# Two-layer graph network: the second layer with edge products in two 64-partition halves, 2 and 1 pulled tiles in turn, scalar compares, and one bank for the MLP

**Trace summary.** The page is one execution under the profiler, slowest core; times in us unless marked ns, Lnnn a source line. Parts: engine busy times, 40 slices in busy tenths (PEclk is TensorE's granted clock), DMA queues, the critical chain, the costliest instruction groups (busy, mean ns, idle before and its releaser), DMA issues.

```text
span 748.7 us, 12433 instructions
## 1 busy us (share of the span) xinstructions
PE 610.2 (81%) x4413; PEld 490.8 (66%) x4413; DVE 497.7 (66%) x795; ACT 239.7 (32%) x506; POOL 515.4 (69%) x541
## 2 busy tenths in 40 slices
PE   0059889787878539999899999998999989898954
PEld 0048778686767527788676767776667768676743
DVE  7868777787887435777677556667655676666223
ACT  3477767585867321111111111111111111111112
POOL 8477777777771067777777777777777777777740
PEclk9999989999999859999899999998989989989655
DMA  5411121121220012332232222232322222322212
GB/s 144 93 34 40 41 54 38 41 53 41 54 50 9 9 41 62 69 72 60 62 70 62 62 61 61 61 65 60 69 61 60 61 62 61 70 62 61 47 24 65
DMA packets 40850, 42.48 MB, mean 57 GB/s; under 512 B 23791, under 2 KB 30547, under 8 KB 40795
## 3 DMA queue, kind: packets, MB, share of 16 engines
q0 software_dynamic: 16704, 25.69, 17.2%
q1 hardware_dynamic: 15692, 11.62, 6.0%
q10 hardware_dynamic: 8399, 4.47, 2.3%
HBM read 38.14 MB, written 3.60 MB: 56 GB/s over the span
## 4 chain that ended last, share of the span: by engine, by line
POOL 46%; issue 17%; DVE 15%; PE 14%; ACT 2%; DVEq 1%; DMA 1%; POOLq 0%; SPq 0%; ACTq 0%
POOL rows L483 46%; DVE onehot_space L629 7%; PE psum L1332 5%; PE psum L1272 3%; PE psum L1318 2%; DVE lo_onehot L629 1%; PE psum L1341 1%; DVE dense_sum L724 1%; PE psum L1281 1%; DVE x_mid L829 1%; PE psum L1411 1%; PE psum L1205 1%; DVE h2T_space L703 1%; DVE sums L698 1%; DVE block_stats L502 1%
## 5 line engine op out<-in xcount | busy, mean ns | idle before, releaser
L483 POOL DMA_INDIRECT rows<-feature_table,src_idx x366 | 346.1, 946 | 147.8 <-issue 110.9
L434 POOL DMA_INDIRECT rows<-feature_table,src_idx x156 | 153.0, 981 | 57.0 <-issue 56.7
L1233 PE MATMUL psum<-h_parts,onehot_space 125*128 125x288 bf16 x1250 | 192.0, 320 | 0.0
L1233 PEld LDWEIGHTS psum<-h_parts,onehot_space 125*128 125x128 f16 x1250 | 131.7, 109 | 67.4 <-issue 22.5
L1103 ACT ACTIVATE message<-message 128x480 f32<-128x480 f32 x104 | 54.2, 523 | 377.1 <-DVE message L666 375.6
L679 DVE TENSOR_TENSOR onehot_space<-pulled_src,psum 125x3200 f16<-125x3200 int32 x50 | 173.8, 3478 | 0.0
L666 DVE TENSOR_TENSOR message<-rows,psum 128x480 f32<-128x480 f32 x104 | 48.0, 503 | 147.9 <-DMA rows<-feature_table,src_idx 126.8
L1332 PE MATMUL psum<-h_parts_space,countsT 125*120 125x291 bf16 x650 | 106.9, 297 | 0.6 <-DVE sums L698 0.6
L1238 PE MATMUL psum<-w_edge_wide,edges 33*128 33x96 f32 x732 | 95.7, 281 | 0.0
L1238 PEld LDWEIGHTS psum<-w_edge_wide,edges 33*128 33x128 f32 x732 | 87.1, 191 | 13.1 <-issue 13.1
L1216 PE MATMUL psum<-onehot,message 128*96 128x76 f32 x832 | 86.0, 259 | 9.7 <-ACT message L1103 9.6
(11 more groups left out here) (109 smaller groups left out, 408.0 us busy)
## 6 DMA issues: line engine op xcount, KB each, us to landing
rows<-feature_table,src_idx POOLq DMA_INDIRECT x522, 2.5
edges<-edge_attr SPq DMA_DIRECT2D x52, 128.0 KB, 2.4
pulled_src<-pulled_sources ACTq DMA_DIRECT2D x52, 62.5 KB
feature_table<-h SPq DMA_DIRECT2D x6, 210.0 KB
x_sb<-x SPq DMA_DIRECT2D x3, 210.0 KB
out<-x_mid SPq DMA_DIRECT2D x3, 210.0 KB
feature_table<-h SPq DMA_DIRECT2D x4, 126.0 KB
feature_table<-h SPq DMA_DIRECT2D x2, 168.0 KB
```

Source lines behind the costliest of these rows:

```text
L434: nc.gpsimd.indirect_dma_start(out=rows[:, u % SLOTS, j, 0:FEAT], out_offset=None, in_=tables[0], in_offset=bass.IndirectOffsetOnAxis(ap=s ...
L483: nc.gpsimd.indirect_dma_start(out=rows[:, k, j, 0:FEAT], out_offset=None, in_=tables[1], in_offset=bass.IndirectOffsetOnAxis(ap=src_idx[: ...
L1233: nc.tensor.matmul(pulled_rows, pull_onehot[:, k % 2, b, :], h1_parts[:, b].rearrange("s i f -> s (i f)"), start=False, stop=(b == BLOCKS ...
```

**Timings so far.**

| | before |
|---|---|
| median of 3 runs | 750.82 us (749.96 to 750.88) |
| profiled execution: its time / its span | 750.54 us / 748.7 us |
| PE busy | 610.2 us (81%) |
| PE weight loads busy | 490.8 us (66%) |
| DVE (VectorE) busy | 497.7 us (66%) |
| ACT (ScalarE) busy | 239.7 us (32%) |
| POOL (GpSimd) busy | 515.4 us (69%) |
| mean granted TensorE clock, 300 to 340 us / 500 to 700 us | 1.00 / 0.89 |

**Reference program.**

```python
h = jnp.maximum(_layernorm(x, axis=-1), 0.0)
x = x + layer0(h)            # mean over the edges of h[src], then W; plus h @ B
h = jnp.maximum(_layernorm(x, axis=-1), 0.0)
x = x + layer1(h)

def layer1(x):               # here x is h
    msg = jax.nn.relu(x[src] + edge_attr @ We + be)
    aggr = jax.ops.segment_sum(msg, dst, num_segments=x.shape[0])
    h = x + aggr
    h = jax.nn.relu(h @ W1 + b1) @ W2 + b2
    mean = jnp.mean(h, axis=0); var = jnp.mean(jnp.square(h - mean), axis=0)
    return jax.nn.relu((h - mean) * jax.lax.rsqrt(var + BN_EPS) * gamma + beta)
```

**Modification.** Pulled tiles: 2 in every even group and 1 in every odd one, so that two groups gather 13 tiles; this holds to the end. The one-hots are made for two groups at a time (three tiles, 384 edges) by 25 `tensor_scalar` compares, one per block of nodes, from sources that are centred and cast to fp16. Each of their two buffers now shares its SBUF with layer 0's one-hots, counts and sums. Edge attributes lie in two halves, at partitions 0 and 64, with the weights at both places; the products of the two halves alternate, and there is one pair of PSUM banks (1 and 2) for the gathered tiles, not two. The pulled rows get PSUM banks of their own, and their edge product is added as the last of their accumulation. Part of the transposes of layer 1's `h` moves into layer 0's steps, the rest into the first four groups. The MLP of chunks 0 to 4 goes half by half through one bank, one part per group; the last chunk's uses four banks. The loops over rounds are unrolled.

```diff
-PULLED = TILES_PER_GROUP - 1
-LAST_PULLED = 1
+PULLED = (2, 1)
+PULLED_BANKS = ((3, 4), (6,))
+BATCH = sum(PULLED)
+EDGE_ROWS = (0, TILE // 2)
+FIRST_BLOCKS = 13
...
-                    for j in range(PULLED if is_pulled(k, r == ROUNDS - 1) else TILES_PER_GROUP):
+                    for j in range(gathered_tiles(group)):
...
-            def make_pull_onehot(r, k):
-                dve.wait_ge(pulled_src_loaded[k], (r + 1) * 16)
-                shape = [PARTS, BLOCKS, TILE]
-                nc.vector.tensor_tensor(
-                    pull_onehot[:, k % 2],
-                    pulled_src[:, k, :].rearrange("p (o e) -> p o e", o=1).to_broadcast(shape),
-                    own_nodes_ps.rearrange("p (b o) -> p b o", o=1).to_broadcast(shape),
-                    ALU.is_equal).then_inc(pull_onehots, 1)
+            def centre_sources(batch):
+                dve.wait_ge(pulled_src_loaded[batch % 2], (batch // 2 + 1) * 16)
+                nc.vector.tensor_scalar(centred_src[:, batch % 2], pulled_src[:, batch % 2], -float(CENTRE), None,
+                                        ALU.add).then_inc(sources_centred, 1)
+            def pull_onehots_of(batch, blocks):
+                if blocks.start == 0:
+                    centre_sources(batch)
+                    dve.wait_ge(sources_centred, batch + 1)
+                    if batch > 1:
+                        dve.wait_ge(pulled, BATCH * (batch - 1))
+                    if batch == 0:
+                        dve.wait_ge(counted, PAIRS * PERIODS)
+                for b in blocks:
+                    last = nc.vector.tensor_scalar(pull_onehot[batch % 2][:, b], centred_src[:, batch % 2],
+                                                   own_centred[0:PARTS, b:b + 1], None, ALU.is_equal)
+                if blocks.stop == BLOCKS:
+                    last.then_inc(pull_onehots, 1)
...
                 if u == PERIODS - 1:
+                    pull_onehots_of(0, range(FIRST_BLOCKS))
                     reduce_unit(u)
                     add_dense(u)
+                    pull_onehots_of(0, range(FIRST_BLOCKS, BLOCKS))
...
+                batch = (group + 4) // 2
+                if batch < N_BATCHES:
+                    pull_onehots_of(batch, range(FIRST_BLOCKS, BLOCKS) if group % 2 else range(FIRST_BLOCKS))
                 dve.wait_ge(scattered[1], group + 1)
...
-            def edge_products(r, k, pulled, general):
-                pe.wait_ge(edges_loaded[k % EDGE_SLOTS], (r * (SLOTS // EDGE_SLOTS) + k // EDGE_SLOTS + 1) * 16)
-                parity = 0 if general else k % 2
-                if pulled:
-                    pe.wait_ge(pull_onehots, r * SLOTS + k + 1)
-                    pulled_rows = pulled_ps[parity].rearrange("e i f -> e (i f)")
-                    nc.tensor.matmul(pulled_rows, edges[:, k % EDGE_SLOTS, PULLED * TILE:], w_edge_wide[:],
-                                     start=True, stop=False)
+            def pull_rows(group):
+                batch = group // 2
+                pe.wait_ge(pull_onehots, batch + 1)
+                if group > 1:
+                    pe.wait_ge(summed, 2 * (group - 1))
+                for i, bank in enumerate(PULLED_BANKS[group % 2]):
+                    tile = i + PULLED[0] * (group % 2)
                     for b in range(BLOCKS):
...
+            def edge_products(slot, loads, tiles):
+                pe.wait_ge(edges_loaded[slot], loads * 32)
+                for j in range(HALF_GROUP):
+                    for half, row in enumerate(EDGE_ROWS):
+                        tile = half * HALF_GROUP + j
...
+                        last = nc.tensor.matmul(products, edges[row:row + EDGE_FEAT + 1, slot, j * TILE:(j + 1) * TILE],
+                                                w_edge_sb[row:row + EDGE_FEAT + 1], start=(tile < tiles), stop=True)
...
+            def group_edge_products(group):
+                if group > 0:
+                    pe.wait_ge(summed, 2 * group)
+                edge_products(group % EDGE_SLOTS, group // EDGE_SLOTS + 1, gathered_tiles(group))
...
+            def message_group(group):
+                if group + 1 < N_GROUPS:
+                    pull_rows(group + 1)
+                    group_edge_products(group + 1)
+                scatter_messages(*divmod(group, SLOTS), general=False)
+                if group < len(LATE_TURNED):
...
+                    transpose_h(1, *LATE_TURNED[group], MLP_BANK)
+                if mlp_part(group):
+                    mlp_in_one_bank(*mlp_part(group))
```

More of the change, by code:

```diff
@@ L83 @@
     AUX_LAST[CHUNK_PERIODS[c]].append(("neigh", c))
+EARLY_TURNED = [c for c in range(N_CHUNKS) if CHUNK_PERIODS[c] + 3 < PERIODS]
+for c in EARLY_TURNED:
+    for half in range(2):
+        AUX_LAST[CHUNK_PERIODS[c] + 2 + half].append(("turned1", c, half))
+LATE_TURNED = [(c, half) for c in range(len(EARLY_TURNED), N_CHUNKS) for half in range(2)]
 AUX_USES = [use for u in range(PERIODS) for use in AUX_FIRST[u] + AUX_LAST[u]] + [("neigh", N_CHUNKS - 1)]
@@ L86 @@
                     ] + [("neigh", c) for c in range(N_CHUNKS)]
-assert sorted(map(str, AUX_USES)) == sorted(map(str, GENERAL_AUX_USES))
+assert sorted(str(use) for use in AUX_USES if use[0] != "turned1") == sorted(map(str, GENERAL_AUX_USES))
 assert all(AUX_USES.index(("self", c)) < AUX_USES.index(("neigh", c)) for c in range(N_CHUNKS))
+assert all(AUX_USES.index(("self", c)) < AUX_USES.index(("turned1", c, 0)) for c in EARLY_TURNED)
 def chunks_with_neigh_at(step):
@@ L108, in chunk_blocks, with gathered_tiles, mlp_part @@
     return slice(CHUNKS[c].start, CHUNKS[c].stop)
[L111 to L124, removed]
+def gathered_tiles(group):
+    return TILES_PER_GROUP - PULLED[group % 2]
+def mlp_part(group):
+    r, k = divmod(group, SLOTS)
+    return (CHUNK_COMPLETE.index(r), k) if r in CHUNK_COMPLETE else None
 def chunk_nodes(c):
@@ L180, in gnn_two_layers @@
         h_rest = h2T_space[0:PARTS, 0:BLOCKS * FEAT].rearrange("p (b f) -> p b f", f=FEAT)
-        sums = [sb(f"sums{layer}", [ROW, N_NODES + UNIT_WINDOW]) for layer in range(2)]
+        SUMS_COLUMNS = N_NODES + UNIT_WINDOW
+        BATCH_COLUMNS = BLOCKS * BATCH_EDGES
+        COUNTS_COLUMNS = 2 * BLOCKS * SLOTS_OF_UNIT
+        shared = sb("shared", [TILE, max(2 * BATCH_COLUMNS, BATCH_COLUMNS + COUNTS_COLUMNS + 2 * SUMS_COLUMNS)], fp16)
+        first_sums = BATCH_COLUMNS + COUNTS_COLUMNS
+        sums = [shared[0:ROW, first_sums:first_sums + 2 * SUMS_COLUMNS].bitcast(fp32),
+                sb("sums1", [FEAT, SUMS_COLUMNS])[:]]
         src_idx = sb("src_idx", [TILE, N_TILES + SLOTS * TILES_PER_GROUP], i32)
@@ L256, in gnn_two_layers @@
         wide_ps = psum[0:1, 0, N_TILES:N_TILES + 4]
[L257 to L262, removed]
+        edge_ps = [psum[:, 1 + half, 0:HALF_GROUP * FEAT].rearrange("p (t f) -> p t f", f=FEAT) for half in range(2)]
         def node_ps(bank, c, width):
@@ L280, in gnn_two_layers @@
         RESULT_BANK = 2
-        mm1_banks, mm2_banks = (5, 6), (5, 6)
-        TRANSPOSE_BANKS = (3, 5, 4, 1)
+        MLP_BANK = 5
+        LAST_MM1_BANKS, LAST_MM2_BANKS = (1, 2), (3, 4)
         numbers_ps = psum[:, 7, 0:KEYS]
-        own_nodes_ps = psum[0:PARTS, 7, KEYS:KEYS + BLOCKS]
-        def transposed_ps(layer, c, half):
-            return half_ps(AUX if layer == 0 else TRANSPOSE_BANKS[(2 * c + half) % 4], c, half)
         x_loaded = [sem(f"x_loaded{c}") for c in range(N_CHUNKS)]
@@ L316, in gnn_two_layers @@
         table_written = [sem(f"table_written{layer}") for layer in range(2)]
-        transposed = sem("transposed")
-        hT_copied = sem("hT_copied")
+        transposed = [sem(f"transposed{layer}") for layer in range(2)]
+        hT_copied = [sem(f"hT_copied{layer}") for layer in range(2)]
         self_done = sem("self_done")
@@ L371, in _, with load_edges @@
         def _(sp):
+            def load_edges(group):
+                slot = group % EDGE_SLOTS
+                for half, row in enumerate(EDGE_ROWS):
+                    sp.dma_start(edges[row:row + EDGE_FEAT, slot, :], edge_attr[group, half]
+                                 ).then_inc(edges_loaded[slot], 16)
             for c in range(N_CHUNKS):
@@ L386, in _ @@
                     for k in range(EDGE_SLOTS):
[L387 to L394, removed]
+                        load_edges(k)
+            for group in range(EDGE_SLOTS, N_GROUPS):
+                sp.wait_ge(edge_terms, 2 * (group - EDGE_SLOTS + 1))
+                load_edges(group)
             for c in range(N_CHUNKS):
@@ L408, in _ @@
             pool.wait_ge(gate_passed[1], 1)
-            nc.gpsimd.memset(edges[EDGE_FEAT:, :, :], 1.0).then_inc(sums_cleared, 1)
+            for row in EDGE_ROWS:
+                last = nc.gpsimd.memset(edges[row + EDGE_FEAT:row + EDGE_FEAT + 1, :, :], 1.0)
+            last.then_inc(sums_cleared, 1)
             for layer in range(2):
                 pool.wait_ge(sums_cleared, layer + 1)
```

(182 more changed lines are left out.)

215 lines of the change are left out of this document (83 added, 132 removed).

**Effect.** Change in run time: -2.5%.

The changed kernel took 732.66 us (median of four runs, 728.13 to 733.90) against 750.76 us before; the ratio is 0.975, with a 95% interval of 0.9708 to 0.9792.

A forecast was written before the change was run, and what follows sets the result against it. The prediction took GpSimd's gathers to bound the kernel where the change acts, with TensorE nearly level. Its terms, 750.8 - 35 + 6 + 5 - 1 + 5, gave 731 us; it forecast 730 us, 8 times in 10 between 714 and 760.

The forecast's parts named there:

- GpSimd bounds layer 1, and 28 gathers less are 35 us: Layer 1: GpSimd's gathers, 1.25 us apiece, hardly ever wait; going from 366 to 338 saves 35 us.
- TensorE comes out nearly level, 6 us for stretches in which it is the later one: Layer 1: TensorE needs 14.9 to 17.0 us per two groups against 16.2 us of gathers; 6 us added.
- The compares hold up some gathers, since they read and write only SBUF, 5 us: Layer 1: gathers starting under one of 650 VectorE compares take 1.20 us instead of 0.95; 5 us added.
- The way to end slower that I named: Layer 1: compares hold up nearly every gather, 338 at 1.50 us, time near 806 us; slower had chance 0.20.
- Layer 0 pays 5 us: Layer 0: twelve compares in its tail and the moved transposes in its full steps add 5 us.
- The tail gives back 1 us: After layer 1's last gather: the tail becomes about 1 us shorter.
- The compares fit into VectorE's time: Layer 1: compares for two groups take 10.4 us on VectorE at the old one-hot's 1.09 ns per column, which fits.

**Why the prediction was right in its sum and wrong in some of its terms.**

The kernel went from 750.76 us to 732.66 us because layer 1 issues 338 gathers instead of 366 and GpSimd, which issues them one after another at 1.249 us each, sets the pace of that layer: 28 x 1.249 us = 35.0 us less. With one tile pulled in every group (364 gathers) and all else of the change kept, the kernel took 758.43 us. In the profiled executions about half of the 35 us is given back: 14.2 us by longer gathers and 7.7 us by a later start of layer 1's gathers, less 3.4 us after the last of them.

- **GpSimd bounds layer 1, and 28 gathers less are 35 us.** Right. In the profile after, GpSimd waits for no other engine between the gathers, and the stretch of its gathers fell from 457.4 us to 436.5 us in spite of the longer gathers.
- **TensorE comes out nearly level, 6 us for stretches in which it is the later one.** Wrong: TensorE was never the later one for GpSimd, which waited for no engine between its gathers, and the term is 0. I had left open if the two halves of the edge products overlap. They do (eight tiles in 1.14 us, and 1.66 us with the halves put in turn), and two groups hold 14.4 us of TensorE's work against 16.8 us of gathers. Even with the halves put in turn the kernel took 730.98 us.
- **The compares hold up some gathers, since they read and write only SBUF, 5 us.** That they hold up gathers was right; the reason and the size were not. The gathers took 988 ns in the mean instead of 946 ns, 14.2 us in all, of which some 13 us are the compares'. With the compares' sources laid out in three rows with gaps they still read and wrote only SBUF, but ran slower (404 ns instead of 318 ns each); the gathers took 948 ns and the kernel 722.25 us, 10.4 us less. So it takes the fast form of the compares to hold up the gathers; that they read and write only SBUF is not enough. I had taken 0.25 us for a meeting from one row, of another operation (an addition of two tensors), and guessed the number of meetings. Some 63 gathers lost only 0.1 us each, but two lost 4.2 us and 2.2 us, as they lasted to the end of a whole train of compares. The way to end slower that I named, nearly every gather held up by 0.25 us, did not come: 270 of the 338 kept their 0.94 us.
- **Layer 0 pays 5 us.** It paid 7.7 us in the profiled execution: 2.8 us for the 12 compares between VectorE's last additions and the normalisation, 0.3 us behind them, and 4.6 us before layer 0's last multiply. The 4.6 us are not explained: two more loads of weights and the moved transposes lie there, neither was tried alone, and where layer 0 had the same instructions up to that multiply the loss was 1.5 us (with the sources in three rows) and 4.1 us (with the halves of the edge products in turn).
- **The tail gives back 1 us.** It gave 3.4 us, of which 2.2 us are the MLP of the last chunk but one, most of which was finished earlier.
- **The compares fit into VectorE's time.** Right: 159.3 us in 26 pairs of groups are 6.1 us for each pair, less than the 10.4 us at the old rate per column.

My terms beside the 35 us made 15 us; the measured ones are 0 + 14.2 + 7.7 - 3.4 = 18.5 us. The sum came out close by luck: TensorE's term, which did not come, made room for the gathers', which was nearly three times as large.

**What to carry to other kernels.**

When an engine issues work at a fixed pace and never waits, count its issues: here 26 gathers moved to TensorE, which had slack, were worth 25.8 us (1.25 us each, less what the wider compares took back), and 0.52 us less of TensorE's work in each group (the side-by-side halves) was worth nothing. An operation's fastest form can be the wrong one while GpSimd issues gathers on the critical path: here a compare that was 27% slower made the kernel 10.4 us faster. New work on VectorE is best put under another engine's time: of 25 compares at the end of layer 0, the 13 under TensorE's multiply were free and the other 12 cost 2.8 us.

**What the runs showed of the hardware that was not expected.**

A gather can be held up for a whole train of compares (5.14 us and 3.14 us instead of 0.94 us), but of the 150 gathers of the changed kernel that overlap a train, 82 kept their 0.94 us and 63 took 0.1 us more. The two were not picked by chance alone: the first and the 290th gather of the layer were held up in the changed kernel, and the same two, for 5.19 us and 3.13 us, with the halves of the edge products in turn. With one pulled tile per group the first gather also started within a train of 25 compares (256 columns wide) and took 1.00 us, while another took 2.17 us. What decides between these cases was not found.

The layout of a compare's source alone, with the same elements and the same destination, moved one compare from 307 ns to 404 ns (medians) and gave GpSimd its usual pace back, but for the three gathers beside an addition to `hT` (1.34 to 1.46 us).
